# Graph attention kernel: selection arrays in PSUM, and the second tile of each group of layer one fetched row by row

## What was changed

In the choice of granules three wide arrays (`asks`, `nodes`, `need`) move from SBUF into the four PSUM banks of `ps_sums`; a scan takes a broadcast zero in place of `asks`, and one VectorE copy (`row` from `own_row`) is folded into the operation before it. `own_loop` shares the room of `top`. In layer one the list of single rows now holds two tiles of each group. GpSimd gathers 62 tiles in place of 63 for groups 2 to 25. The rows of the second tile are fetched one by one, 96 of them by ScalarE in two halves, one on either side of its part of the node update, for the group two further on, and 32 by SP. SP no longer waits until the whole group two before has been summed, but for its first two tiles.

```diff
-            sp.dma_start(dram["singles"].rearrange("(b t) e -> t b e", t=2)[half:half + 1],
-                         singles[half * ROWS:half * ROWS + 1, :, :]).then_inc(singles_out, 16)
+            sp.dma_start(dram["singles"].rearrange("(b t) x e -> t x b e", t=2)[half],
+                         singles[half * ROWS:half * ROWS + 2, :, :]).then_inc(singles_out, 16)
...
+    in_psum = ps_free[:, :, :].rearrange("p s c -> p (s c)")
+    asks = nodes = need = in_psum
...
-        nc.scalar.copy(nodes, node).then_inc(converted, 1)
         nc.scalar.copy(edges, edge).then_inc(converted, 1)
+        act.wait_ge(scanned, 1)
+        for s in range(SLOTS):
+            nc.scalar.copy(ps_free[:, s, :], node[:, s * 512:(s + 1) * 512]).then_inc(converted, 1)
...
-        mine.did(v.tensor_tensor_scan(until, asks, asks, 0.0, ALU.add, ALU.max))
+        mine.did(v.tensor_tensor_scan(until, asks, zeros, 0.0, ALU.add, ALU.max))
...
-        mine.then(v.scalar_tensor_tensor(out=own_row, in0=nodes, scalar=1.0, in1=loops, op0=ALU.add, op1=ALU.mult))
-        mine.then(v.scalar_tensor_tensor(out=own_row, in0=edges, scalar=-1.0, in1=own_row, op0=ALU.add, op1=ALU.add))
+        mine.then(v.scalar_tensor_tensor(out=nodes, in0=nodes, scalar=1.0, in1=loops, op0=ALU.add, op1=ALU.mult))
...
-        mine.then(v.tensor_copy(row, own_row))
+        mine.then(v.scalar_tensor_tensor(out=row, in0=edges, scalar=-1.0, in1=nodes, op0=ALU.add, op1=ALU.add))
...
+        def own_second(i):
+
+            return 1 if alone and not (isinstance(i, int) and i == 0) else 0
...
-                    for r in range(half * rows + alone, (half + 1) * rows):
+                    for r in range(half * rows + alone + own_second(i), (half + 1) * rows):
...
+                def fetch_rows(numbers, of, tile, to_signal):
+                    _, batch = nc.values_load_multi_w_load_instructions(
+                        numbers, engines=[mybir.EngineType.SP], min_val=0, max_val=NODES,
+                        skip_runtime_bounds_check_because="rows are nodes or the one beyond")
+                    for n, at in enumerate(batch):
+                        sp.dma_start(fetched[of + n:of + n + 1, tile, :], table[bass.ds(at, 1), :]
+                                     ).then_inc(to_signal, 16)
...
-                        wait_alone(sp, summed, (2 * i + half + 1) * rows, sp_passed)
+                        wait_alone(sp, summed, (2 * i + half) * rows + 1 + own_second(i), sp_passed)
...
+                            fetch_rows(single_rows[0:1, half, 0, e:e + REG_BATCH], e, half * rows, single_landed[half])
+                        if own_second(i):
+                            for e in range(OWN_ROWS, P, REG_BATCH):
+                                fetch_rows(single_rows[0:1, half, 1, e:e + REG_BATCH], e, half * rows + 1,
+                                           second_landed[half])
...
+            def list_second(group, half):
+
+                act.dma_start(second_rows[:, half, :], dram_singles[bass.ds(group, 1), 1, :]).then_inc(second_in, 16)
+
+            def fetch_second(half, rows_from, rows_to):
+
+                for e in range(rows_from, rows_to, REG_BATCH):
+                    size = min(REG_BATCH, rows_to - e)
+                    _, batch = nc.values_load_multi_w_load_instructions(
+                        second_rows[0:1, half, e:e + size], engines=[mybir.EngineType.Activation], min_val=0,
+                        max_val=NODES, skip_runtime_bounds_check_because="rows are nodes or the one beyond")
+                    for n, at in enumerate(batch):
+                        act.dma_start(fetched[e + n:e + n + 1, half * rows + 1, :], table[bass.ds(at, 1), :]
+                                      ).then_inc(second_landed[half], 16)
...
+                    ahead = alone and not last
+                    if ahead:
+                        list_second(group + 2, half)
                     act.wait_ge(exponents_ready, group + 1)
...
                     nc.scalar.copy(weights_now[:, :, :], turned_weights).then_inc(weights_copied, 1)
+                    if ahead:
+                        wait_alone(act, second_in, 16 * group + 16, act_passed)
+                        wait_alone(act, summed, (group + 2) * rows + 2, act_passed)
+                        fetch_second(half, 0, OWN_ROWS // 2)
                     if chunks[half]:
                         update["loop"]["scalar"](act, group - LAG)
+                    if ahead:
+                        fetch_second(half, OWN_ROWS // 2, OWN_ROWS)
```

More of the change, by code:

```diff
@@ L83 @@
 REG_BATCH = 32
+OWN_ROWS = 96
 SLOTS = 4
@@ L636, in tensor @@
                     pe.wait_ge(places_out, b - 1)
-                to = ps_free[b % 2]
+                to = ps_free[:, b % 2, :]
                 if b:
@@ L640, in tensor @@
                 nc.tensor.transpose(to[0:1, P:2 * P], node[:, b, 1:2], keep["ident"][:, :])
-                nc.tensor.transpose(ps_free[2 + b % 2][:, 0:P], loop[:, b, :], keep["ident"][:, :]).then_inc(rows_turned, 1)
+                nc.tensor.transpose(ps_free[:, 2 + b % 2, 0:P], loop[:, b, :], keep["ident"][:, :]).then_inc(rows_turned, 1)
     def scalar(act):
@@ L645, in scalar @@
             act.wait_ge(rows_turned, b + 1)
-            nc.scalar.copy(keep["places"][:, b * P:(b + 1) * P], ps_free[2 + b % 2][:, 0:P]).then_inc(places_out, 1)
+            nc.scalar.copy(keep["places"][:, b * P:(b + 1) * P], ps_free[:, 2 + b % 2, 0:P]).then_inc(places_out, 1)
         act.wait_ge(places_out, BLOCKS)
@@ L670, in vector @@
             for half in range(2):
-                of = slice(half * ROWS, half * ROWS + 1)
+                of = slice(half * ROWS, half * ROWS + 2)
                 mine.did(v.tensor_copy(singles[of, lo:hi, :], row[of, lo:hi, :]))
@@ L681, in vector @@
                 dve.wait_ge(rows_turned, b + 1)
-                of, cols = ps_free[b % 2], slice(b * P, (b + 1) * P)
+                of, cols = ps_free[:, b % 2, :], slice(b * P, (b + 1) * P)
                 if b:
@@ L686, in vector @@
         dve.wait_ge(rows_out, BLOCKS)
+        dve.wait_ge(places_out, BLOCKS)
     def marked(eng):
@@ L836, in choose_granules @@
     keys, low, edge, node = (wide(n, I32) for n in range(4))
-    edges, nodes, asks, loops, others, state = (wide(n) for n in range(4, 10))
-    until, need, own_row, row = wide(10), wide(11), wide(0), wide(4, I32)
+    in_psum = ps_free[:, :, :].rearrange("p s c -> p (s c)")
+    asks = nodes = need = in_psum
+    edges, loops, others, state = wide(4), wide(7), wide(8), wide(9)
+    until, row = wide(10), wide(0, I32)
     code, packed = wide(5, I32), wide(6, I32)
@@ L850, in choose_granules @@
     parts = m.sbuf("parts", [P, 4], BF16)
-    line = m.sbuf("line", [1, 4, P + 1])
+    line = scratch[0:1, 12 * COLS - 4 * (P + 1):12 * COLS].rearrange("o (n c) -> o n c", n=4)
     wanted = m.sbuf("wanted", [P, SHIFTS])
     bounds = m.sbuf("bounds", [P, 2, SHIFTS])
-    lane_wide = m.sbuf("lane_wide", [P, P])
+    zero = m.sbuf("zero", [P, 1])
+    zeros = zero[:, 0:1].to_broadcast([P, COLS])
+    lane_wide = keep["ps_node"][:, 384:384 + P]
     counts = m.sbuf("counts", [P, SHIFTS])
@@ L921, in tensor @@
                 pe.wait_ge(ranked, n - SLOTS + 1)
-            nc.tensor.matmul(ps_free[n % SLOTS][:, :], above[:, n, :], centred[:, :], start=True, stop=True
+            nc.tensor.matmul(ps_free[:, n % SLOTS, :], above[:, n, :], centred[:, :], start=True, stop=True
                              ).then_inc(spread, 1)
@@ L934, in scalar @@
                 act.wait_ge(ranked, n - 1)
-            nc.scalar.activation(spare[:, n % 2, :], ps_free[n % SLOTS][:, :], ACT.Sign, bias=bounds[:, 0, n:n + 1], scale=-1.0,
+            nc.scalar.activation(spare[:, n % 2, :], ps_free[:, n % SLOTS, :], ACT.Sign, bias=bounds[:, 0, n:n + 1], scale=-1.0,
                                  accum_out=counts[:, n:n + 1]).then_inc(ranked, 1)
@@ L940, in vector @@
         mine = Steps(dve, step)
+        mine.did(v.memset(zero[:, :], 0.0))
         dve.wait_ge(keys_in, 16)
@@ L979, in vector @@
         dve.sem_inc(limited, 1)
-        dve.wait_ge(converted, 2)
-        mine.then(v.scalar_tensor_tensor(out=own_row, in0=nodes, scalar=1.0, in1=loops, op0=ALU.add, op1=ALU.mult))
-        mine.then(v.scalar_tensor_tensor(out=own_row, in0=edges, scalar=-1.0, in1=own_row, op0=ALU.add, op1=ALU.add))
+        dve.wait_ge(converted, 1 + SLOTS)
+        mine.then(v.scalar_tensor_tensor(out=nodes, in0=nodes, scalar=1.0, in1=loops, op0=ALU.add, op1=ALU.mult))
         dve.wait_ge(turned, 2)
         mine.did(v.tensor_copy(few[:, 1:2], ps_limit))
-        mine.then(v.tensor_copy(row, own_row))
+        mine.then(v.scalar_tensor_tensor(out=row, in0=edges, scalar=-1.0, in1=nodes, op0=ALU.add, op1=ALU.add))
         mine.then(v.tensor_scalar(need, state, few[:, 1:2], few[:, 0:1], ALU.is_ge, ALU.add))
@@ L998, in vector @@
         mine.did(v.tensor_scalar(centred[:, :], granules_until, -float(centre), None, ALU.add))
```

(40 more changed lines are left out.)

## The program it belongs to

```python
def gat_conv(x, src, dst, W, att_src, att_dst, bias, heads):
    h = (x @ W).reshape(N, heads, Fout)
    a_s, a_d = einsum('nhc,hc->nh', h, att_src), einsum('nhc,hc->nh', h, att_dst)
    e = leaky_relu(a_s[src] + a_d[dst], 0.2)
    ex = exp(e - segment_max(e, dst)[dst])
    alpha = ex / (segment_sum(ex, dst)[dst] + 1e-16)
    return segment_sum(h[src] * alpha[:, :, None], dst).reshape(N, heads * Fout) + bias

src, dst = edges plus one loop per node      # 200,000 edges, 12,500 nodes, 64 features
g = gat_conv(gat_conv(service_emb, heads=2) through elu, heads=1)
out = concat(user_emb[user_idx], g[context_idx]) @ fc_w + fc_b    # 2048 x 12500
```

## The kernel as it stood

| | before |
|---|---|
| median of 3 runs | 3435.15 us (3433.34 to 3437.59) |
| the profiled execution's own time | 3432.21 us |
| its span in the trace | 3430.4 us |
| VectorE busy | 2566.5 us (75%) |
| TensorE busy | 2004.9 us (58%) |
| GpSimd busy | 1867.1 us (54%) |
| ScalarE busy | 160.3 us (5%) |
| GpSimd gathers of rows, line 1426 | 1766, of 967 ns in the mean |
| SP transfers of one row, line 1458 | 3328, first at 502.1 us, last at 2522.7 us |

### Its profile

The page is one execution under the profiler, slowest core; times in us unless marked ns, Lnnn a source line. Parts: engine busy times, 40 slices in busy tenths (PEclk is TensorE's granted clock), DMA queues, the critical chain, the costliest instruction groups (busy, mean ns, idle before and its releaser), DMA issues. The chain is left out here.

```text
span 3430.4 us, 45468 instructions
## 1 busy us (share of the span) xinstructions
PE 2004.9 (58%) x8022; PEld 1190.8 (35%) x8023; DVE 2566.5 (75%) x6016; ACT 160.3 (5%) x434; POOL 1867.1 (54%) x1934
## 2 busy tenths in 40 slices
PE   1221113655666555566666666555566245999999
PEld 1211111222332222232332323222233124888887
DVE  9999988777888777778887887777777454555554
ACT  0000002000000000000000000000000000100000
POOL 1420058777777777777777777777772753300000
PEclk6555555887888777778778787777777667999999
DMA  2100021111111111111111111111110117845544
GB/s 95 42 0 0 0 62 36 30 30 30 31 34 31 31 31 31 31 32 31 31 31 31 31 33 31 32 31 31 31 24 11 28 20 183 236 199 236 236 183 195
DMA packets 114059, 212.14 MB, mean 62 GB/s; under 512 B 67255, under 2 KB 70443, under 8 KB 101223
## 3 DMA queue, kind: packets, MB, share of 16 engines
q0 software_dynamic: 61184, 64.57, 11.2%
q1 hardware_dynamic: 38480, 123.94, 9.3%
q10 hardware_dynamic: 14096, 20.85, 1.8%
HBM read 94.66 MB, written 113.17 MB: 61 GB/s over the span
## 5 line engine op out<-in xcount | busy, mean ns | idle before, releaser
L1426 POOL DMA_INDIRECT layer_fetched<-table,graph_rows_now x1766 | 1708.4, 967 | 591.9 <-issue 538.0
L1505 PE MATMUL layer_ps_sum<-layer_onehot,layer_fetched 128*65 128x256 f32 (+1 forms) x3584 | 1175.9, 437 | 283.9 <-DVE layer_onehot L1670 222.4
L1670 DVE SCALAR_TENSOR_TENSOR layer_onehot<-layer_ps_weights,layer_places_now,layer_weights_now 128x256 f32<-128x256 f32 (+1 forms) x1792 | 825.6, 463 | 35.2 <-issue 34.1
L1658 DVE TENSOR_TENSOR graph_acc<-graph_acc,layer_ps_sum 65x256 f32 (+1 forms) x1792 | 716.5, 400 | 50.7 <-PE layer_ps_sum L1505 29.6
L1505 PEld LDWEIGHTS layer_ps_sum<-layer_onehot,layer_fetched 128*65 128x65 f32 x3584 | 436.7, 153 | 899.7 <-DVE layer_onehot L1670 849.1
L1902 DVE TENSOR_TENSOR dense_results<-dense_ps,dense_fc_b 128x500 f32<-128x500 f32 x400 | 271.1, 678 | 250.5 <-PE dense_ps L1957 250.5
L1957 PE MATMUL dense_ps<-dense_w_high,dense_x_low 128*128 128x500 f32 x800 | 312.1, 390 | 0.0
L1957 PE MATMUL dense_ps<-dense_w_high,dense_x_high 128*128 128x500 f32 x800 | 311.3, 389 | 0.0
L1957 PE MATMUL dense_ps<-dense_w_low,dense_x_high 128*128 128x500 f32 x800 | 311.2, 389 | 0.0
L1484 PE MATMUL layer_ps_scores<-all_ident,layer_fetched 128*64 128x128 f32 (+1 forms) x112 | 29.5, 414 | 350.8 <-DMA layer_fetched<-table,graph_rows_now 350.8
L1581 DVE TENSOR_TENSOR layer_own_loop<-layer_ps_scores,graph_marks 64x256 f32<-64x256 f32 (+1 forms) x30 | 11.9, 398 | 260.8 <-PE layer_ps_scores L1484 260.8
(11 more groups left out here) (335 smaller groups left out, 1875.0 us busy)
## 6 DMA issues: line engine op xcount, KB each, us to landing
out<-dense_results SPq DMA_DIRECT2D x80, 1250.0 KB, 4.4
layer_fetched<-table SPq DMA_DIRECT2D x3328, 0.3 KB
layer_fetched<-table,graph_rows_now POOLq DMA_INDIRECT x1766, 2.4
dense_raw<-in_L_rec_fc_w ACTq DMA_DIRECT2D x4, 2500.0 KB, 12.6
dense_fc_b<-in_L_rec_fc_b ACTq DMA_DIRECT2D x5, 1250.0 KB, 13.9
table<-sort_table SPq DMA_DIRECT2D x1, 3369.1 KB
sort_nodes<-in_L_rec_service_emb SPq DMA_DIRECT2D x1, 3125.0 KB
sort_table<-in_L_rec_service_emb SPq DMA_DIRECT2D x1, 3125.0 KB
```

Source lines behind the costliest of these rows:

```text
L1426: nc.gpsimd.indirect_dma_start(fetched[:, r, :], None, table, bass.IndirectOffsetOnAxis(ap=rows_now[:, r:r + 1], axis=0)).then_inc(landed[ ...
L1505: nc.tensor.matmul(ps_sum[r % SLOTS][0:LOADS, 0:heads * P], fetched[:, half * rows + r, 0:LOADS], onehot[:, r % SLOTS].rearrange("p h c -> ...
L1658: v.tensor_tensor(to, to, ps_sum[q % SLOTS][0:LOADS, 0:heads * P].rearrange("p (h c) -> p h c", h=heads), ALU.add).then_inc(added, 1)
L1670: v.scalar_tensor_tensor(out=onehot[:, r % SLOTS, :, :], in0=lane_close.unsqueeze(1).to_broadcast([P, heads, P]), scalar=places_now[:, r:r ...
```

## Measured

Change in run time: -0.96%.

The changed kernel takes 3403.18 us (median of 4 runs, 3399.72 to 3404.22) beside 3436.37 us for the kernel before on the same chip (median of 4, 3433.34 to 3438.88). The ratio is 0.9904, with a 95% interval of 0.9893 to 0.9916: 33 us less, between 29 and 37. The profiled executions differ by less, 3403.65 us against 3432.21 us, because the one of before lies 4 us under its median. So the trace has 28.6 us to account for (spans 3430.4 and 3401.8 us).

The account below looks back on a forecast made before the run. GpSimd's gather queue was taken to bound layer one. From 3435 us, 30 us came off for 24 gathers, zero for the PSUM work, and a few us were left for groups where SP comes last: 3411 us, between 3397 and 3470 us.

Parts of the forecast that it names:

- this queue sets the pace: Layer one: GpSimd's queue, 399 gathers in 500 us at 1.25 us each, idling only for its own issue, bounds each group.
- 24 times 1.25 us is 30 us, all on the path: Layer one: one gather of 1.25 us less in each of 24 groups shortens the kernel by the full 30 us.
- the work in PSUM ahead of layer one ... I count it as zero, within 3 us: Ahead of layer one: one wide copy fewer, some operands perhaps slower; net effect zero, within 3 us.
- SP needs about 76 us, just under the pace: SP in layer one: 160 rows at 0.456 us make 73 us, plus 2 to 3 us, under 77.5 us per group.
- the earlier release of the buffer lets SP run through: SP in layer one: the buffer's earlier release lets SP go on without stopping; no size given.
- The way to end slower, SP and ScalarE hindering each other: Layer one issue: 0.04 us more per row, some 4 us per group, kernel about 3480 us; chance of slower overall 0.25.
- ScalarE's room: Layer one: 48 rows, 22 us, fit ScalarE's idle 29.5 us before the node update or 35 us before the next exponents.
- some 6 us set aside for groups in which SP comes last: Layer one: allowance, given as a few us, for a group here and there in which SP comes last.

## Afterwards

### Why the prediction was right, and which of its terms were off

The forecast was 3411 us (3397 to 3470), 24 us less than before; the measured change is 33 us less (29 to 37), 3403.18 us against 3436.37 us.

**The main cause is the gather that was taken from GpSimd's queue in 24 of layer one's 26 groups.** The prediction said that this queue sets the pace, so that a gather less in a group is time won. With the new fetching and all arrays of the choice of granules in SBUF as before, the kernel took 3405.1 us against 3435.7 us, ratio 0.9919 (0.9905 to 0.9933); its five executions lay between 3403.1 and 3420.9 us, all of them under the quickest of the kernel before (3431.4 us). GpSimd's queue set the pace before and sets it after: from group 2 on it idles only 0.3 us at a time, for its own issue. Leaving out the second tile's rows altogether brought at most 3 us more (3400.3 us by the medians, and nothing by the ratios to the kernel before, 0.9906 against 0.9904), so the rows that SP and ScalarE fetch in the gather's place are all but free. That step of the prediction held.

**The term "24 times 1.25 us is 30 us, all on the path" was too large in the traced executions.** The 24 groups took 79.03 us each before and 78.30 us after, 17.5 us in all. The count fell as forecast, but the gathers that are left got longer: what groups 2 to 25 spent in gathers beyond their usual 0.94 us added up to 9.0 us before and 20.9 us after. 17.7 us of the latter, and 7.5 us of the former, are beside two operations of the node update that read and write SBUF alone. The timeline of the changed kernel shows both:

```profile
1231.44 1.61 POOL L1444 DMA_INDIRECT layer_fetched<-table,graph_rows_now  x1 [0.30 <-issue]
1231.75 0.48 DVE L1181 TENSOR_SCALAR graph_nodes_now<-graph_nodes_now,all_b 128x512 f32<-128x512 f32 x1
...
1238.14 0.68 DVE L1188 SCALAR_TENSOR_TENSOR graph_nodes_now<-graph_nodes_now 128x512 f32<-128x512 f32 x1
1238.34 1.30 POOL L1444 DMA_INDIRECT layer_fetched<-table,graph_rows_now  x1 [0.31 <-issue]
```

Whether a gather is hit hangs on where it stands when the operation runs. Five executions of one and the same kernel (the new fetching, all arrays in SBUF) lay between 3403.1 and 3420.9 us, and the slowest, the only one with a trace, had 23.8 us of such stretching. It is open what sets where the gathers stand: without the second tile's rows the stretching was 14.0 us in one trace, which isn't enough to tell the transfers' part from chance. Nor do these traces settle the term for quick executions: the three quick ones of that kernel (3403.1 to 3405.1 us) lie 31 to 33 us under the kernel before, although their start had nothing to win, which is about the 30 us of the term. There is no trace of one.

**The step "the work in PSUM ahead of layer one ... I count it as zero, within 3 us" failed.** With the arrays in PSUM and the fetching of before, the kernel took 3425.4 us against 3434.7 us, ratio 0.9971 (0.9960 to 0.9982). I had looked at VectorE's operations only, and these changed by about 1 us in sum: a scan takes 4.42 us either way, two one-input operations that now write PSUM take 1.1 us more each (1.23 to 2.29 us, 1.35 to 2.42 us), and a copy of 1.2 us is gone. What changed was the gathers beside them: the 63 of group 0 took 91.7 us before and 72.4 us after. With one array alone in PSUM, the one that the widest comparison reads, two gathers fell from 4.97 and 4.29 us to 0.94 us, and the kernel took 3428.7 us against 3435.7 us. The gain ends at some 9.5 us, since GpSimd then waits 9.8 us for group 0 to be summed.

The Trainium skill, "SBUF — State Buffer", section "Who interferes with whom", says that a VectorE instruction with two inputs in SBUF contends with a GpSimd instruction that reads SBUF, and one with at most one such input does not, outside the modes that take both of VectorE's port pairs, which a copy, a cast or a tensor_scalar can enter. The traces agree: 4.21 us for a gather beside the scan with both inputs in SBUF, 0.94 us beside the one with an input in PSUM, and 1.61 us in the rows above beside a TENSOR_SCALAR with one wide input, in SBUF.

**"SP needs about 76 us, just under the pace" was wrong by 3 us.** SP takes 158.1 us for two groups, 79.0 us each, and that is over GpSimd's 78.3 us. The term that was mis-sized is the price of a row. SP reads its row numbers 32 at a time, and the stretch of 96 rows from which the prediction took 0.456 us a row holds only two of the three register loads that 96 rows need. A group's 128 rows took 58.8 us before and its 160 rows take 74.2 us after, from the first row to the last: the 32 rows more, with their load, are 15.4 us, or 0.481 us a row. At that price 160 rows make 77 us and not 73, and the 2.1 us left for the list and the loop's turn are what was forecast, 2 to 3. What the prediction named in passing, that the earlier release of the buffer lets SP run through, is what carries it: SP begins group 2 some 15 us before group 0 has been summed and uses the lead up over the layer. With the late release of before, the changed kernel took 3415.6 us, 12 us more, and TensorE waited last for single rows in 21 of 24 groups in place of 2.

**The way to end slower, SP and ScalarE hindering each other, did not come about.** The prediction priced it at 0.04 us a row and 4 us per group. SP issued 96 rows, two register loads among them, in 43.78 us in the kernel before, where ScalarE fetches none. In the changed kernel 96 rows took 43.41 us while ScalarE issued 83 of its own, and 43.42 us late in the layer while it issued none. The median issue stayed at 218 ns.

**ScalarE's room was read rightly.** 48 rows were put at 22 us and took 20.2 and 21.1 us, with at most 2.6 us ahead of them to read the first row numbers, inside gaps of 29.5 and 35 us.

So in the traced executions the terms missed in both directions: 12.5 us too much for the shorter groups, 9.5 us too little for the start, and some 6 us set aside for groups in which SP comes last, of which next to nothing was needed. That the total came near was in part luck. By the medians the parts don't add up either: the arrays alone brought 9 us, the fetching alone 31 us, both together 33 us. Since the kernel with the fetching alone varies by 18 us, it stays open how much of the 33 us is the start's; the fetching gives most of it in any case. The last 2 us of the traced difference lie behind layer one and were not looked into.

### What to carry to other kernels

When GpSimd's gathers set the pace, look at the length of single gathers, not only at their count: the longest here, of 4 to 5 us, stood beside wide VectorE operations with two inputs in SBUF, and moving one input of such an operation to PSUM freed them at no cost to the operation (4.42 us for the scan and 9.28 us for the two comparisons either way). Time the one-input operations that write the moved array, too: two of them took 1.1 us longer. A queue that is slower than the pace can still be hidden if it is let start early and the loop is short; work out its time per round and its lead, and the number of rounds after which the lead is gone. And where a busy share counts no issuing, read the room of a queue from the timeline, from the end of one batch to the next operation.

### What the runs showed that I had not expected

- A gather started beside a scan over 128x2048 elements in SBUF took 4.21 us, and with one input of the scan in PSUM 0.94 us. The scan took 4.42 us in both.
- The same kernel varied by 18 us in five executions (3403.1 to 3420.9 us), while the kernel before varied by 7 us in fifteen (3431.4 to 3438.4 us).
- A transfer of one row holds SP's queue for 218 ns and ScalarE's for 228 ns in the median: ScalarE issues such rows about as fast as SP.
- A second queue that issues at the same time did not slow SP's: in the changed kernel 96 rows of SP took 43.41 us with 83 rows of ScalarE beside them, and 43.42 us with none.
- Not every wide VectorE operation on SBUF stretches a gather: in the kernel before one of 0.94 us lay wholly beside a TENSOR_REDUCE of 128x2048 elements (2.28 us), while beside TENSOR_SCALARs of the same size, with one input, gathers took 1.5 to 2.1 us.
